# Row-maximum pass of a causal attention taken two heads at a time: paired score banks and a two-deep ring in place of four single banks

## The chip, the cores and the metric

The kernel runs on 1 core of one Trainium2 chip. The metric is device time in microseconds (us) of one execution, lower is better. Engines are named as in the profile: PE is the matmul engine (TensorE), PEld its weight loads, DVE the vector engine, ACT the scalar engine, POOL is GpSimd, SP the sync engine that issues transfers.

## The reference

One transformer layer over one sequence of 4096 positions of width 256, in float32:

```python
q, k = rope(split_heads(x @ Wq.T + bq)), rope(split_heads(x @ Wk.T + bk))   # 16 heads of 16
v = split_heads(x @ Wv.T + bv)
att = softmax(where(tril, q @ k.T / 4, -inf))          # 4096 x 4096, causal, per head
x = layernorm(x + (att @ v merged) @ Wo.T + bo)
h = silu(tlin(x, w1)) * tlin(x, w2)                     # tlin: x @ w.T * scale, ternary w, 1024 wide
h = gelu(tlin(gelu(tlin(h, h1)), h2))
out = layernorm(x + tlin(h, w3))
```

## The kernel before

Four stages follow each other: `project` (q, k, v and rope), `attend`, `widen` and `narrow` (projection, norms and the feed-forward part). Only `attend` is touched by the change.

`attend` works in blocks. A block is a quad of 4 heads and a chunk c of 512 queries (8 chunks, 4 quads, 32 blocks); the chunks go up (c = 0 to 7) in quads 0 and 2 and down in quads 1 and 3, so the sizes of neighbouring blocks differ little. A block is worked on twice.

The row pass finds each query's maximum. A row unit (`row_unit`, L422) is one matmul for 128 queries of one head against up to 512 keys (L436), into one PSUM bank; where the keys reach the diagonal (s == c) its width is 128, 256, 384 or 512 and a second matmul adds the mask (L439). DVE reduces each bank to one maximum per partition (`segment`, L501, the reduction at L506). After the last row unit of a block `finish` (L509) makes five small dependent DVE operations (L513 to L522) out of them, and a "turn" (a matmul with the identity, L430, copied out at L530) puts the maxima along the free dimension. SP stores them and loads them back as three more rows under the stacked q (`store_max`, L385).

The key pass does the attention. A key unit (`key_unit`, L442) is one matmul with keys on partitions (L452; mask at L455), ACT takes the exponential (L559), and for each group of four key units, one per head, `values(g - 1)` multiplies the previous group's exponentials with the values, eight matmul instructions in column tiles of 32 (L471).

On PE everything is one stream written at build time: before each key unit come as many row units as `rows_before_keys` (L263) finds due, so that the row pass stays 28 x 512 score columns ahead of the key pass. While the next block is larger than the present one, more than one row unit goes with each key unit; while it is smaller, fewer. There are 576 groups. The turn of a block stands TURN_LAG = 4 row units after its last one.

The row banks are a ring of RING_R = 4 (`row_ps`, L320), the key banks one of RING_K = 3; with the output bank all 8 banks are in use. PE waits before a row unit until the unit four places earlier has been reduced:

```python
if r >= RING_R:
    pe.wait_ge(rows_taken, r - RING_R + 1)
bank = row_ps[r % RING_R]
```

A wait at a row unit holds everything behind it on PE, the key units and the values matmuls too.

Of the kernel before, what the change touches and what calls it, by code (L numbers as in the profile page):

```python
# [18 lines left out]
F32 = mybir.dt.float32  # L19
# [6 lines left out]
P = 128  # L26
# [5 lines left out]
CH = 512  # L32
NCH = T // CH
TPC = CH // P
NT = T // P
QUAD = 4
# [7 lines left out]
TERMS = [(0, 0), (0, 1), (1, 0), (1, 1), (0, 2), (2, 0)]  # L44
SROWS = HD * len(TERMS)
TURN = -1
TURN_LAG = 4
SLACK = 28 * CH
FIRST_AHEAD = 3
RING_R = 4  # L50
RING_K = 3
RING_P = 4
MASKED = -1e30
# [184 lines left out]
def attend_plan():  # L238

    blocks = []  # L240
    for quad in range(NQUAD):
        blocks += [(quad, c) for c in (range(NCH) if quad % 2 == 0 else reversed(range(NCH)))]
    units = [(n, i, h, s) for n, (_, c) in enumerate(blocks) for i in range(TPC) for h in range(QUAD) for s in range(c + 1)]
    groups = [(n, j) for n, (_, c) in enumerate(blocks) for j in range(TPC * (c + 1))]
    last_unit = {x[0]: k for k, x in enumerate(units)}
    turn_after = {min(k + TURN_LAG, len(units) - 1): n for n, k in last_unit.items()}
    rows = []
    for k, x in enumerate(units):
        rows.append(x)
        if k in turn_after:  # L250
            rows.append((turn_after[k], TURN, 0, 0))
    return blocks, rows, groups


def row_width(c, i, s):
    return CH if s < c else (i + 1) * P


def key_start(c, j):
    return max(0, j * P - c * CH)  # L260


def rows_before_keys(blocks, rows, groups):  # L263

    turn_at = {n: r for r, (n, i, _, _) in enumerate(rows) if i == TURN}
    size = [QUAD * TPC * (c * CH + (TPC + 1) * P // 2) for _, c in blocks]
    total = sum(size)
    before, r, row_cols, key_cols, start = [], 0, 0, 0, 0
    for n, j in groups:
        c = blocks[n][1]  # L270
        for h in range(QUAD):
            if (j, h) == (0, 0):
                start = key_cols
            rise = size[n + 1] if n + 1 < NQUAD * NCH else 0
            goal = min(total, start + size[n] + SLACK + (key_cols - start) * rise // size[n])
            while r < len(rows) and (row_cols < goal or rows[r][1] == TURN):
                m, i, _, s = rows[r]
                row_cols += 0 if i == TURN else row_width(blocks[m][1], i, s)
                r += 1
            assert r > turn_at[n]  # L280
            before.append(r)
            key_cols += CH - key_start(c, j)
    assert r == len(rows)
    return before


def attend(nc, io, qp_d, kp_d, v_d, max_d, o_d):

    blocks, rows, groups = attend_plan()
# [7 lines left out]
    MR = PARTS * QUAD * TPC  # L297

    with ExitStack() as ctx:
# [6 lines left out]
        qst = [sb(f"q_stack{u}", [P, NCH, QUAD, CH], BF16) for u in range(2)]  # L306
        kst = [sb(f"k_stack{u}", [P, QUAD, T], BF16) for u in range(2)]
# [5 lines left out]
        ident = sb("ident", [P, P], BF16)  # L313
        mask = sb("mask", [P, P], BF16)
        segmax = sb("segmax", [P, 2, QUAD * TPC, NCH])
        negmax = sb("negmax", [P, QUAD * TPC])
        maxrest = sb("maxrest", [P, QUAD * TPC])
        maxparts = sb("maxparts", [P, 2, PARTS, QUAD * TPC], BF16)
        maxrows = sb("maxrows", [MR, 2, P], BF16)
        row_ps = [ctx.enter_context(nc.psum_tensor(f"at_row{i}", [P, CH], F32)) for i in range(RING_R)]  # L320
        key_ps = [ctx.enter_context(nc.psum_tensor(f"at_key{i}", [P, CH], F32)) for i in range(RING_K)]
        o_ps = ctx.enter_context(nc.psum_tensor("at_o", [P, CH], F32))

# [8 lines left out]
        rows_taken = sem("rows_taken")  # L332
# [87 lines left out]
        @block.tensor  # L420
        def _(pe):
            def row_unit(r):  # L422

                n, i, h, s = rows[r]
                if r >= RING_R:
                    pe.wait_ge(rows_taken, r - RING_R + 1)
                bank = row_ps[r % RING_R]
                if i == TURN:
                    pe.wait_ge(maxparts_ready, n + 1)
                    nc.tensor.matmul(bank[0:MR, 0:P], maxparts[:, n % 2, :, :].rearrange("p a r -> p (a r)"), ident[:, :],  # L430
                                     start=True, stop=True).then_inc(rows_ready, 1)
                    return
                quad, c = blocks[n]
                u = quad % 2
                w = row_width(c, i, s)
                last = nc.tensor.matmul(bank[:, 0:w], qst[u][0:SROWS, c, h, i * P:(i + 1) * P],  # L436
                                        kst[u][0:SROWS, h, s * CH:s * CH + w], start=True, stop=(s < c))
                if s == c:
                    last = nc.tensor.matmul(bank[:, w - P:w], mask[:, :], ident[:, :], start=False, stop=True)  # L439
                last.then_inc(rows_ready, 1)  # L440

            def key_unit(g, h):  # L442

                n, j = groups[g]
                quad, c = blocks[n]
                u = quad % 2
                m = QUAD * g + h
                q0 = key_start(c, j)
                if m >= RING_K:
                    pe.wait_ge(probs_ready, m - RING_K + 1)  # L450
                bank = key_ps[m % RING_K]
                last = nc.tensor.matmul(bank[:, q0:CH], kst[u][0:SROWS + PARTS, h, j * P:(j + 1) * P],  # L452
                                        qst[u][0:SROWS + PARTS, c, h, q0:CH], start=True, stop=(j < TPC * c))
                if j >= TPC * c:
                    last = nc.tensor.matmul(bank[:, q0:q0 + P], ident[:, :], mask[:, :], start=False, stop=True)  # L455
                last.then_inc(keys_ready, 1)

            def values(g):

                n, j = groups[g]  # L460
                quad, c = blocks[n]
                u = quad % 2
                q0 = key_start(c, j)
                if j == 0 and n > 0:
                    pe.wait_ge(out_taken, n)
                if j == 0 and n % NCH == 0:
                    pe.wait_ge(values_loaded[quad], 16)
                pe.wait_ge(probs_ready, QUAD * (g + 1))
                for h in range(QUAD):
                    at = j * QUAD * VW + h * VW  # L470
                    last = nc.tensor.matmul(o_ps[32 * h:32 * h + 32, q0:CH], vq[u][:, at:at + 32],  # L471
                                            probs[:, g % RING_P, h, q0:CH], start=(j == 0), stop=(g == last_group[n]))
                last.then_inc(probs_used, 1)

            pe.wait_ge(consts_ready, 2)
            pe.wait_ge(pad_ready, 2)
            done = 0
            for g, (n, j) in enumerate(groups):
                for h in range(QUAD):
                    for r in range(done, before[QUAD * g + h]):  # L480
                        m, i, head, s = rows[r]
                        if (i, head, s) == (0, 0, 0):
                            quad, c = blocks[m]
                            if quad == 0:
                                pe.wait_ge(first_loaded[c], 12 * 16)
                            elif m % NCH == 0:
                                pe.wait_ge(stacks_loaded[quad], 30 * 16)
                        row_unit(r)
                    done = before[QUAD * g + h]
                    if j == 0 and h == 0:  # L490
                        if n % NCH == 0 and n < 2 * NCH:
                            pe.wait_ge(ones_ready[n // NCH], 1)
                        pe.wait_ge(max_stored[n % 4], 16 * (n // 4 + 1))
                    key_unit(g, h)
                if g > 0:
                    values(g - 1)
            values(NG - 1)

        @block.vector
        def _(dve):  # L500
            def segment(r):  # L501

                n, i, h, s = rows[r]
                w = row_width(blocks[n][1], i, s)
                dve.wait_ge(rows_ready, r + 1)
                nc.vector.tensor_reduce(segmax[:, n % 2, h * TPC + i, s:s + 1], row_ps[r % RING_R][:, 0:w],  # L506
                                        op=ALU.max, axis=AX.X).then_inc(rows_taken, 1)

            def finish(n):  # L509
# [15 lines left out]
            def take_turn(r):  # L525
                n = rows[r][0]
                dve.wait_ge(rows_ready, r + 1)
                if n >= 2:
                    dve.wait_ge(max_spilled, 16 * (n - 1))
                nc.vector.tensor_copy(maxrows[:, n % 2, :], row_ps[r % RING_R][0:MR, 0:P]).then_inc(rows_taken, 1)  # L530

            dve.wait_ge(consts_loaded, 32)
            nc.vector.tensor_copy(ident[:, :], ident32[:, :]).then_inc(consts_ready, 1)
# [660 lines left out]
```

## Time and profile before

| | |
|---|---|
| median of 3 runs | 3086.63 us (3085.66 to 3089.17) |
| the profiled execution: its time | 3089.17 us |
| the profiled execution: its span, first to last instruction | 3087.4 us |
| attention: first row matmul to last turn | 191.3 to 1825.0 us |
| busy over the span | PE 93%, DVE 67%, ACT 42% |

The time of the profiled execution and its span differ by 1.8 us, which lies around the span. The busy shares are averages over four stages with different limits; what the change is worth has to be read from the attention stage. In the lists the idle time of an engine is put down to what it waited for last.

### The profile page before, as it was taken

How to read it: one execution, taken by the hardware profiler on the slowest of the kernel's cores; microseconds unless marked ns; L12 is line 12 of the kernel's file. 1: busy time of each engine (PE TensorE's matmuls, PEld its weight loads, DVE VectorE, ACT ScalarE, POOL GpSimd, SP SyncE). 2: the span in 40 equal slices, each digit the busy share in tenths (PEclk: the TensorE clock that was granted, in tenths of full speed). 3: DMA queues.
4: the chain of work that ended last, by engine and by line, in shares of the span. 5: the costliest groups of instructions: out<-in, count | busy, mean ns of one | idle time of the engine just before them, and what ended most of it. 6: DMA issues, size and time to landing. Idle time of an engine off the chain costs nothing. (4 is left out here: it accounts for less than half of the span.)

```text
span 3087.4 us, 40615 instructions
## 1 busy us (share of the span) xinstructions
PE 2862.5 (93%) x15648; PEld 1514.1 (49%) x15648; DVE 2063.2 (67%) x3638; ACT 1302.7 (42%) x2545; POOL 95.5 (3%) x122
## 2 busy tenths in 40 slices
PE   8949999999999989999999994699999994999998
PEld 4423333333333323333333332477777773888887
DVE  7979999887776779998877743655444432334333
ACT  0005666777777656667777772111111110010110
POOL 0030200020000200000000000000000000000000
PEclk9969999999999989999999997799999997999999
DMA  5541440034000440000000003211111004111200
GB/s 161 153 91 34 65 54 5 5 48 58 5 5 9 62 58 5 5 4 5 5 5 5 5 12 97 77 55 51 54 54 54 34 31 155 69 41 41 82 14 21
DMA packets 86620, 138.35 MB, mean 45 GB/s; under 512 B 27744, under 2 KB 57312, under 8 KB 83776
## 3 DMA queue, kind: packets, MB, share of 16 engines
q1 hardware_dynamic: 72352, 92.06, 9.2%
q0 software_dynamic: 5472, 23.34, 6.1%
q10 hardware_dynamic: 8640, 20.85, 2.1%
q8 instruction: 101, 1.65, 0.2%
q14 instruction: 55, 0.45, 0.1%
HBM read 85.22 MB, written 50.99 MB: 44 GB/s over the span
## 5 line engine op out<-in xcount | busy, mean ns | idle before, releaser
L506 DVE TENSOR_REDUCE at_segmax<-at_row 128x1 f32<-128x512 f32 (+3 forms) x2304 | 1330.3, 639 | 260.5 <-PE at_row L436 193.2
L559 ACT ACTIVATE at_probs<-at_key 128x512 f32<-128x512 f32 (+3 forms) x2304 | 1136.8, 567 | 546.8 <-PE at_key L452 376.8
L436 PE MATMUL at_row<-at_k_stack,at_q_stack 96*128 96x512 bf16 (+3 forms) x2304 | 814.7, 372 | 33.8 <-POOL at_values L362 28.7
L452 PE MATMUL at_key<-at_q_stack,at_k_stack 99*128 99x512 bf16 (+3 forms) x2304 | 814.3, 366 | 20.8 <-DMA at_q_stack<-maxima 11.7
L471 PE MATMUL at_o<-at_probs,at_values 128*32 128x512 f32 (+2 forms) x4608 | 574.7, 571 | 0.0
L436 PEld LDWEIGHTS at_row<-at_k_stack,at_q_stack 96*128 96x128 bf16 x2304 | 223.5, 99 | 595.1 <-DVE at_segmax L506 406.2
L452 PEld LDWEIGHTS at_key<-at_q_stack,at_k_stack 99*128 99x128 bf16 x2304 | 224.6, 98 | 279.2 <-ACT at_probs L559 129.4
L1012 PE MATMUL na_h<-na_h_h,na_h2w_h 128*128 128x512 f32 x512 | 203.5, 397 | 45.9 <-DVE na_h_l L1065 45.9
L1050 ACT ACTIVATE na_h3f<-na_h,na_hs 128x512 f32<-128x512 f32 x64 | 44.0, 688 | 442.0 <-PE na_h L1012 442.0
L746 PE MATMUL wi_f<-wi_h_h,wi_h1w_h 128*128 128x512 f32 x512 | 207.3, 405 | 10.4 <-DVE wi_h_l L877 10.4
L1012 PE MATMUL na_h<-na_h_h,na_h2w_l 128*128 128x512 f32 x512 | 203.2, 397 | 0.0
L1012 PE MATMUL na_h<-na_h_l,na_h2w_h 128*128 128x512 f32 x512 | 203.1, 397 | 0.0
L746 PE MATMUL wi_f<-wi_h_h,wi_h1w_l 128*128 128x512 f32 x512 | 201.5, 394 | 0.0
L746 PE MATMUL wi_f<-wi_h_l,wi_h1w_h 128*128 128x512 f32 x512 | 200.6, 392 | 0.0
L1072 DVE CAST na_h_h<-na_h3f 128x512 fp32r<-128x512 f32 x64 | 27.3, 427 | 252.4 <-ACT na_h3f L1050 252.4
L809 ACT ACTIVATE wi_h<-wi_f,wi_hs 128x512 f32<-128x512 f32 x64 | 44.0, 688 | 342.4 <-PE wi_f L746 342.3
L471 PEld LDWEIGHTS at_o<-at_probs,at_values 128*32 128x32 f32 x4608 | 91.1, 108 | 185.2 <-ACT at_probs L559 139.2
L824 DVE RECIPROCAL wi_recip<-wi_p 128x512 f32<-128x512 f32 x32 | 107.3, 3352 | 93.9 <-PE wi_p L721 93.9
L746 PE MATMUL wi_f<-wi_x1t_h,wi_w_h 128*128 128x512 f32 x256 | 101.6, 397 | 34.1 <-DVE wi_h1w_l L891 34.1
L1012 PEld LDWEIGHTS na_h<-na_h_h,na_h2w_h 128*128 128x128 f32 x512 | 96.6, 189 | 69.4 <-issue 46.3
L439 PE MATMUL at_row<-at_ident,at_mask 128*128 128x128 bf16 x512 | 115.5, 227 | 0.0
L746 PEld LDWEIGHTS wi_f<-wi_h_h,wi_h1w_h 128*128 128x128 f32 x512 | 96.8, 189 | 37.9 <-issue 13.3
(108 smaller groups left out, 2520.9 us busy)
## 6 DMA issues: line engine op xcount, KB each, us to landing
hidden<-wi_h SPq DMA_DIRECT2D x64, 256.0 KB, 2.0
na_h2f<-hidden SPq DMA_DIRECT2D x8, 2048.0 KB, 8.6
at_q_stack<-q_parts POOLq DMA_DIRECT2D x72, 128.0 KB, 23.7
at_k_stack<-k_parts POOLq DMA_DIRECT2D x18, 512.0 KB, 28.4
outputs<-at_outs SPq DMA_DIRECT2D x32, 256.0 KB, 2.0
wi_o<-outputs SPq DMA_DIRECT2D x8, 1024.0 KB, 5.9
q_parts<-pr_parts SPq DMA_DIRECT2D x48, 128.0 KB, 1.9
k_parts<-pr_parts SPq DMA_DIRECT2D x48, 128.0 KB, 2.3
```

The source lines that it names most:

```text
L436: last = nc.tensor.matmul(bank[:, 0:w], qst[u][0:SROWS, c, h, i * P:(i + 1) * P], kst[u][0:SROWS, h, s * CH:s * CH + w], start=True, stop= ...
L439: last = nc.tensor.matmul(bank[:, w - P:w], mask[:, :], ident[:, :], start=False, stop=True)
L452: last = nc.tensor.matmul(bank[:, q0:CH], kst[u][0:SROWS + PARTS, h, j * P:(j + 1) * P], qst[u][0:SROWS + PARTS, c, h, q0:CH], start=True, ...
L471: last = nc.tensor.matmul(o_ps[32 * h:32 * h + 32, q0:CH], vq[u][:, at:at + 32], probs[:, g % RING_P, h, q0:CH], start=(j == 0), stop=(g = ...
L506: nc.vector.tensor_reduce(segmax[:, n % 2, h * TPC + i, s:s + 1], row_ps[r % RING_R][:, 0:w], op=ALU.max, axis=AX.X).then_inc(rows_taken, 1)
L559: nc.scalar.activation(probs[:, g % RING_P, h, q0:CH], key_ps[m % RING_K][:, q0:CH], ACT.Exp).then_inc(probs_ready, 1)
L746: last = nc.tensor.matmul(bank[:, :], w[a][:, k, cols], act_in[b](k), start=(n == 0), stop=(n == 3 * pieces_k - 1))
L809: nc.scalar.activation(h2[:, k % 2, :], fb[k % 4][:, :], ACT.Gelu, scale=hs[:, k:k + 1]).then_inc(hid_taken, 1)
L824: nc.vector.reciprocal(recip[:, q % 2, :], pb[q % 2][:, :]).then_inc(den_taken, 1)
L1012: last = nc.tensor.matmul(hb[k % 4][:, :], h2w[a][:, c, cols], h2[b][:, c, :], start=(m == 0), stop=(m == 3 * FK - 1))
L1050: nc.scalar.activation(h3f[:, k % 2, :], hb[k % 4][:, :], ACT.Gelu, scale=hs[:, k:k + 1]).then_inc(hid_taken, 1)
L1072: nc.vector.tensor_copy(h3[0][:, k, :], h3f[:, k % 2, :]).then_inc(h3_high, 1)
```

## The change

A row unit becomes two heads: the list of units counts pairs p of heads (h = 2p and 2p + 1), each unit makes the two heads' matmuls (and masks) one after the other into the two halves of one PSUM tensor of 2 x 512, and signals once. DVE reduces both halves with one instruction that writes two maxima. The ring is 2 such double banks in place of 4 single ones, the same PSUM. The turn stands 2 pairs after the block's last one, and the column count of the order doubles per unit.

```diff
-TURN_LAG = 4
+TURN_LAG = 2
-RING_R = 4
+RING_R = 2
...
-    units = [(n, i, h, s) for n, (_, c) in enumerate(blocks) for i in range(TPC) for h in range(QUAD) for s in range(c + 1)]
+    pairs = [(n, i, p, s) for n, (_, c) in enumerate(blocks) for i in range(TPC) for p in range(2) for s in range(c + 1)]
...
-                row_cols += 0 if i == TURN else row_width(blocks[m][1], i, s)
+                row_cols += 0 if i == TURN else 2 * row_width(blocks[m][1], i, s)
...
-        row_ps = [ctx.enter_context(nc.psum_tensor(f"at_row{i}", [P, CH], F32)) for i in range(RING_R)]
+        row_ps = [ctx.enter_context(nc.psum_tensor(f"at_row{i}", [P, 2, CH], F32)) for i in range(RING_R)]
...
-                last = nc.tensor.matmul(bank[:, 0:w], qst[u][0:SROWS, c, h, i * P:(i + 1) * P],
-                                        kst[u][0:SROWS, h, s * CH:s * CH + w], start=True, stop=(s < c))
-                if s == c:
-                    last = nc.tensor.matmul(bank[:, w - P:w], mask[:, :], ident[:, :], start=False, stop=True)
+                for b in range(2):
+                    h = 2 * p + b
+                    last = nc.tensor.matmul(bank[:, b, 0:w], qst[u][0:SROWS, c, h, i * P:(i + 1) * P],
+                                            kst[u][0:SROWS, h, s * CH:s * CH + w], start=True, stop=(s < c))
+                    if s == c:
+                        last = nc.tensor.matmul(bank[:, b, w - P:w], mask[:, :], ident[:, :], start=False, stop=True)
                 last.then_inc(rows_ready, 1)
...
+                x = 2 * p * TPC + i
                 dve.wait_ge(rows_ready, r + 1)
-                nc.vector.tensor_reduce(segmax[:, n % 2, h * TPC + i, s:s + 1], row_ps[r % RING_R][:, 0:w],
+                nc.vector.tensor_reduce(segmax[:, n % 2, x:x + TPC + 1:TPC, s], row_ps[r % RING_R][:, :, 0:w],
                                         op=ALU.max, axis=AX.X).then_inc(rows_taken, 1)
```

## Rows read from the trace of the kernel before

**Rows 1.** The page: span, busy time, and 40 slices of the span (77 us each).
```profile
span 3087.4 us, 40615 instructions
PE 2862.5 (93%) x15648; PEld 1514.1 (49%) x15648; DVE 2063.2 (67%) x3638; ACT 1302.7 (42%) x2545; POOL 95.5 (3%) x122
...
PE   8949999999999989999999994699999994999998
...
DVE  7979999887776779998877743655444432334333
...
PEclk9969999999999989999999997799999997999999
```

**Rows 2.** Busy time by stretch of the attention; PEclk is the granted clock.
```profile
191.00:236.00 45.00, 35.01 (x148) 14.52 (x149) 43.76 (x88) 4.95 (x10) 13.89 (x2) 0.60 0.24 54
...
300.00:640.00 340.00, 337.65 (x2079) 113.77 (x2077) 314.19 (x555) 234.96 (x469) 16.20 (x31) 1.00 0.21 30
640.00:1000.00 360.00, 358.27 (x2301) 120.96 (x2300) 272.69 (x507) 265.90 (x543) 16.17 (x31) 1.00 0.19 27
...
1118.00:1140.00 22.00, 21.07 (x130) 7.15 (x125) 20.03 (x42) 12.03 (x25) 0.00 (x0) 0.92 0.01 3
1140.00:1200.00 60.00, 59.03 (x387) 20.89 (x380) 56.63 (x104) 40.38 (x83) 0.00 (x0) 1.00 0.03 11
```

**Rows 3.** Waits of PE between 300 and 1060 us: total, times, longest.
```profile
PE at_row L430 <- DVE at_segmax L506: 2.5, 5, 1.0
PE at_key L452 <- ACT at_probs L559: 1.6, 7, 0.4
PE at_row L436 <- DVE at_segmax L506: 1.0, 5, 0.2
```

**Rows 4.** One group on the timeline: start, duration, instruction [idle before, releaser].
```profile
499.80 0.39 PE L436 MATMUL at_row<-at_k_stack,at_q_stack 96*128 96x512 bf16 x1
...
500.02 0.38 PE L452 MATMUL at_key<-at_q_stack,at_k_stack 99*128 99x512 bf16 x1
...
500.22 2.48 DVE L506 TENSOR_REDUCE at_segmax<-at_row 128x1 f32<-128x512 f32 x4 [0.20 <-PE at_row L436]
...
500.50 2.06 ACT L559 ACTIVATE at_probs<-at_key 128x512 f32<-128x512 f32 x4 [0.95 <-PE at_key L452]
...
501.33 0.38 PE L452 MATMUL at_key<-at_q_stack,at_k_stack 99*128 99x512 bf16 x1
...
501.64 1.07 PE L471 MATMUL at_o<-at_probs,at_values 128*32 128x512 f32 x8
...
502.64 0.39 PE L436 MATMUL at_row<-at_k_stack,at_q_stack 96*128 96x512 bf16 x1
```

**Rows 5.** Groups by line and shape: count, busy us, mean ns, idle before.
```profile
L506 DVE TENSOR_REDUCE at_segmax<-at_row 128x1 f32<-128x512 f32 x1920 | 1215.0, 683 | 213.8 <-PE at_row L436 193.2 <-PE at_row L439 13.5
L559 ACT ACTIVATE at_probs<-at_key 128x512 f32<-128x512 f32 x1920 | 1010.4, 603 | 459.6 <-PE at_key L452 376.8 <-PE at_key L455 80.2
...
L506 DVE TENSOR_REDUCE at_segmax<-at_row 128x1 f32<-128x128 f32 x128 | 35.2, 282 | 10.8 <-PE at_row L439 10.4
...
L513 DVE TENSOR_REDUCE at_negmax<-at_segmax 128x16 f32<-128x128 f32 x4 | 1.1, 286 | 0.1
```

**Rows 6.** The end of a block's row pass and its turn, on the timeline.
```profile
1171.12 0.24 DVE L513 TENSOR_REDUCE at_negmax<-at_segmax 128x16 f32<-128x80 f32 x1
...
1172.02 0.17 DVE L522 TENSOR_TENSOR at_maxparts<-at_maxrest,at_maxparts 128x16 bf16<-128x16 f32 x1
1172.11 1.28 DVE L506 TENSOR_REDUCE at_segmax<-at_row 128x1 f32<-128x512 f32 x2
...
1172.85 0.24 PE L430 MATMUL at_row<-at_ident,at_maxparts 128*48 128x128 bf16 x1 [0.97 <-DVE at_segmax L506]
```

**Rows 7.** All waits of the turn's matmul, by what the engine sat idle for.
```profile
L430 PE MATMUL at_row<-at_ident,at_maxparts 128*48 128x128 bf16 x32 | 7.7, 240 | 18.6 <-DVE at_segmax L506 16.7 <-DVE at_maxparts L522 1.9
```

**Rows 8.** Waits between 1060 and 1140 us.
```profile
PE at_key L452 <- DMA at_q_stack<-maxima: 11.7, 1, 11.7
```

More of the change, by code:

```diff
@@ L242, in attend_plan @@
         blocks += [(quad, c) for c in (range(NCH) if quad % 2 == 0 else reversed(range(NCH)))]
-    units = [(n, i, h, s) for n, (_, c) in enumerate(blocks) for i in range(TPC) for h in range(QUAD) for s in range(c + 1)]
+    pairs = [(n, i, p, s) for n, (_, c) in enumerate(blocks) for i in range(TPC) for p in range(2) for s in range(c + 1)]
     groups = [(n, j) for n, (_, c) in enumerate(blocks) for j in range(TPC * (c + 1))]
-    last_unit = {x[0]: k for k, x in enumerate(units)}
-    turn_after = {min(k + TURN_LAG, len(units) - 1): n for n, k in last_unit.items()}
+    last_pair = {x[0]: k for k, x in enumerate(pairs)}
+    turn_after = {min(k + TURN_LAG, len(pairs) - 1): n for n, k in last_pair.items()}
     rows = []
-    for k, x in enumerate(units):
+    for k, x in enumerate(pairs):
         rows.append(x)
@@ L276, in rows_before_keys @@
             while r < len(rows) and (row_cols < goal or rows[r][1] == TURN):
-                m, i, _, s = rows[r]
-                row_cols += 0 if i == TURN else row_width(blocks[m][1], i, s)
+                m, i, p, s = rows[r]
+                row_cols += 0 if i == TURN else 2 * row_width(blocks[m][1], i, s)
                 r += 1
@@ L422, in row_unit @@
             def row_unit(r):
-                n, i, h, s = rows[r]
+                n, i, p, s = rows[r]
                 if r >= RING_R:
@@ L429, in row_unit @@
                     pe.wait_ge(maxparts_ready, n + 1)
-                    nc.tensor.matmul(bank[0:MR, 0:P], maxparts[:, n % 2, :, :].rearrange("p a r -> p (a r)"), ident[:, :],
+                    nc.tensor.matmul(bank[0:MR, 0, 0:P], maxparts[:, n % 2, :, :].rearrange("p a r -> p (a r)"), ident[:, :],
                                      start=True, stop=True).then_inc(rows_ready, 1)
@@ L480, in _ @@
                     for r in range(done, before[QUAD * g + h]):
-                        m, i, head, s = rows[r]
-                        if (i, head, s) == (0, 0, 0):
+                        m, i, p, s = rows[r]
+                        if (i, p, s) == (0, 0, 0):
                             quad, c = blocks[m]
@@ L501, in segment @@
             def segment(r):
-                n, i, h, s = rows[r]
+                n, i, p, s = rows[r]
                 w = row_width(blocks[n][1], i, s)
+                x = 2 * p * TPC + i
                 dve.wait_ge(rows_ready, r + 1)
-                nc.vector.tensor_reduce(segmax[:, n % 2, h * TPC + i, s:s + 1], row_ps[r % RING_R][:, 0:w],
+                nc.vector.tensor_reduce(segmax[:, n % 2, x:x + TPC + 1:TPC, s], row_ps[r % RING_R][:, :, 0:w],
                                         op=ALU.max, axis=AX.X).then_inc(rows_taken, 1)
@@ L529, in take_turn @@
                     dve.wait_ge(max_spilled, 16 * (n - 1))
-                nc.vector.tensor_copy(maxrows[:, n % 2, :], row_ps[r % RING_R][0:MR, 0:P]).then_inc(rows_taken, 1)
+                nc.vector.tensor_copy(maxrows[:, n % 2, :], row_ps[r % RING_R][0:MR, 0, 0:P]).then_inc(rows_taken, 1)
             dve.wait_ge(consts_loaded, 32)
```

## The prediction

> **What bounds the kernel now.** I read the page's slices first: PE stands at 9 or more tenths through the attention while DVE swings between 7 and 9 [rows 1]. Two engines that full could each be the limit, so the next view is the table by stretch: from 300 to 640 us, chunks going up, PE is busy 337.65 of 340 us and DVE 314.19; from 640 to 1000, chunks going down, PE 358.27 of 360 and DVE only 272.69 [rows 2]. A busy PE may still hide short gaps, so I looked at PE's waits: in the 760 us from 300 to 1060 they sum to 5.1 us [rows 3]. So PE's stream sets the pace, DVE does not. One group on the timeline shows what the stream costs: a row or key matmul of 512 columns starts 0.22 us after the one before (499.80, 500.02), and from the last key unit to the next group's first row unit is 1.31 us (501.33 to 502.64), that is its own 0.22 and 1.09 for the values matmuls [rows 4]. A group with four row units so takes 8 x 0.22 + 1.09 = 2.85 us, in which DVE needs 2.4. Only at small chunks, 191 to 236 us (DVE 43.76 of 45) and again around 1120, is DVE the limit [rows 2].
>
> **What the change does, part by part.**
>
> PE's work stays: the same matmuls and masks, in another order. Nothing is added that PE must stream, so its price is in waits alone.
>
> DVE's reductions: 2304 become 1152 of double width. The trace has no 2 x 512 reduction. From 128 to 512 columns one grows from 282 to 683 ns, 1.044 ns a column [rows 5]; 512 more give 683 + 535 = 1218 ns. Writing several rows costs nothing visible: the reduction of 128 elements to 16 results takes 286 ns, that to 1 result 282 [rows 5]. Back to back, four take 2.48 us [rows 4], so the spacing is (2.48 - 0.68) / 3 = 0.60, and 0.08 of each lies under the next; a pair's spacing is 1.22 - 0.08 = 1.14 in place of 1.20. DVE so gives up 0.06 x 1152 = 70 us of work, nearly all of it under a PE that is the limit. Where DVE is the limit (some 110 us before 300 and the stretch about 1060 to 1140), 5% of at most 150 us is 8; the turns there take part back, so I count -4. Bounds of the reduction: streaming alone, 1.07 us, and two full ones, 1.37.
>
> The Trainium skill, "Advanced Engine Details and Errata", section The Read-Write Bubble, says that the latency shows between instructions and advises tiles of 512 or 1024 elements. "VectorE: DVE Perf Modes", section The TRN2 errata, prices a PSUM read at 120 cycles plus its elements at 0.96 GHz: an estimate of 125 ns saved a pair, 144 us of DVE time in all, twice what the rows give. Both speak for the change, and for the sum neither matters, as DVE is not the limit.
>
> The ring: this is where it costs. Before, a row matmul is followed by its reduction 0.42 us later (499.80 to 500.22, [rows 4]); it ends 0.68 later, and a PE waiting for it starts 0.06 after that (1172.11 + 0.68 = 1172.79; the turn starts at 1172.85, [rows 6]). A bank returns after 1.16 us and the fourth row unit later comes at 0.88 at the very earliest, usually after 1.7. Now a pair is ready only when its second matmul is: 0.22 + 0.42 + 1.22 + 0.06 = 1.92 us from its start until the pair after next may start. The list of the new order can be written out from `rows_before_keys`. Of 575 groups after the first, 447 hold two pairs or fewer; their ring is covered, since two pairs later lies beyond the values matmuls (at least 0.88 + 0.44 + 1.09). In the others a third pair falls in the same group. Without turns, there are 76 groups in which it comes seven slots of 0.22 after the first (rr k rr k k rr k, 1.54 us) and 32 in which it comes six slots after (1.32). PE is short by 0.38 and 0.60: 76 x 0.38 + 32 x 0.60 = 48. After that pair the values matmuls let DVE catch up, so each group pays by itself. A narrow diagonal pair shortens the first and the natural distance alike, I leave it at 47. Nearly all of it lies in the stretches with chunks going up (300 to 640, 1140 to 1480). Eleven groups hold four pairs or more, at the small chunks where DVE was the limit; I count nothing there. Bounds: with reductions of 1.07 the sum is 31, with 1.37 it is 63, and then DVE's own spacing (1.29 x 2.6 pairs = 3.4 us a group against PE's 3.2) adds up to 25.
>
> The turns: a block's last reduction is followed by `finish`, about 1.05 us (1171.12 to 1172.11, and the gap before it), then the first unit of the next block must be reduced before the turn may start; there the turn waited 0.97 us [rows 6], and all turns together 18.6 [rows 7]. Now the distance needed from the last pair's start to the turn is 0.22 + 0.12 (masks) + 0.42 + 1.22 + 1.05 + 1.22 + 0.06 = 4.3 us, in place of 2.95 between the same points. Set against the distance that PE's own work gives in both lists, the 29 later turns are short by 27 us in place of 9, and the row unit behind each, which needs the second pair reduced, by 12 in place of 6. That is +24, between +18 (if the second term is covered) and +34 (if DVE comes to the last pair a third of a us late). Behind each such wait stand key units and values, so ACT idles too.
>
> The key ring: two key units now follow each other more often. An exponential starts 0.48 us after its matmul (500.02 to 500.50, [rows 4]) and takes 0.60 [rows 5]; with 0.06 for the release, the key unit three later may come at 1.14, and in patterns like k k rr k k it would come at 1.10. Of those there are 175 groups. 0.02 each, +3, between nothing (if ACT starts 0.42 after, as DVE does) and 0.04 each, +7.
>
> One relief: at 1098 us PE sat 11.7 us waiting for the stored maxima [rows 8]. What PE loses between 1050 and 1087 shortens that wait if the transfer ends when it did; -4, between 0 and the whole 11.7.
>
> **Sum**: 47 + 24 - 4 + 3 - 4 = +66 on the profiled execution's 3089.2, 3155; that one is 2.5 above the median, so 3153.
>
> **The rivals.**
>
> DVE relief decides (faster). If the 1.92 us don't bite, because third pairs find their bank free, what is left is the DVE-limited stretches: -12 at most, 3075. It decides if a pair's bank returns within 1.3 us, which even the 1.07 us bound doesn't allow (1.77). For it: DVE at 314 of 340 us [rows 2]. Against it: 5 us of waits in 760 [rows 3]. 7%.
>
> The waits are absorbed (no change): gaps that the model of a busy PE hides, or the next groups' slack. The time would be 3087, or 3075 to 3093. Against it: PE has no slack in either list, and streams without a gap in the group shown [rows 4]. 5%.
>
> The clock. Where PE waited more, its granted clock was lower: 0.92 from 1118 to 1140 with PE busy 21.07 of 22, 0.60 from 191 to 236 with 35.01 of 45, and 1.00 from 300 to 640 with 337.65 of 340 [rows 2]. The waits I forecast leave PE some 5 to 8% idle in 680 us of rising chunks. If the clock falls to 0.92 there, it is at its lower level (1.2 GHz in place of 2.4) for 16% of the time and loses 8%: +54, 3207. The Trainium skill, "TensorE: Matmul & The Clock Gate", section A second HAM failure mode: psum-queue depth-cycling, describes just this: short idles between groups that cycle PSUM banks make the clock swing. Against it: single idles of 0.4 to 1.3 us each, and a turn wait of 0.97 at 1172 stands in a stretch at 1.00 [rows 2, 6]. 13%.
>
> DVE becomes the limit: with 1.37 us reductions, +63 + 25 + 34 less the 5 of the rest, 3204. 5%, as the row with 16 results shows no price for them.
>
> The main case has 70%, its own range 3118 to 3190.
>
> **How the numbers follow.** About 0.2%, 6 us, is what can be told from no change. Faster 0.07, same 0.05, slower 0.88. The range from 3105 to 3197 leaves out faster and same (12) and the far end of the two dear cases (about 9).
>
> **What would show it.** PE's waits from 300 to 1060 rise from 5 to about 45 us, almost all at `at_row` L436 released by `at_segmax`, at 0.4 and 0.6 us each, more than 50 in number between 300 and 640 and few from 640 to 1000. The reduction 2 x 512 takes 1.22 us. Turn waits reach about 1 us each. The attention ends about 60 us later and the stages behind it keep their 1240 us. Wrong it is if the bank returns sooner than 1.9 us, if the clock row falls, or if the wait for the maxima at 1098 grows instead of shrinking.

## The result, and the profile after

The changed kernel takes 3158.33 us (median of 4 runs, 3155.8 to 3160.52) against 3086.14 for the one before (4 runs): a ratio of 1.0232 with a 95% interval of 1.0215 to 1.025. It is 72 us slower; forecast were 3153 and +66.

The page of the changed kernel: span, busy time, slices of 79 us.

```profile
span 3156.6 us, 39463 instructions
PE 2880.8 (91%) x15648; PEld 1507.6 (48%) x15648; DVE 1997.0 (63%) x2486; ACT 1327.8 (42%) x2545; POOL 95.7 (3%) x122
...
PE   8948999999999989999999996499999995899998
...
PEclk9959999999999989999999998699999997899999
```

DVE has 66 us less to do (2063.2 to 1997.0, forecast 70), PE the same 15648 matmuls, and the span is 69.2 us longer. The two rows of PEclk are nearly the same [rows 1], and the mean granted clock was 0.964 and is 0.962; but the third slice, the beginning of the attention, shows 5 in place of 6. From 191 to 300 us, first the kernel before, then the changed one:

```profile
191.00:300.00 109.00, 95.81 (x518) 35.30 (x519) 103.82 (x204) 42.21 (x83) 13.89 (x2) 0.80 0.16 39
```
```profile
191.00:300.00 109.00, 88.97 (x471) 32.81 (x471) 91.00 (x106) 36.33 (x74) 14.32 (x3) 0.75 0.16 36
```

The granted clock there was 0.80 and is 0.75, some 11 us more at the lower of its two levels. At half the clock PE loses at most half of the time, so this can cost 5 us at most. Over the whole attention it stands at the lower level for 67 us before and 84 after, which can cost 9 us at most.

Busy time by stretch of the changed kernel (columns as in [rows 2]; the first rising stretch of chunks, the falling one behind it, the second rising one; DVE is the third engine's column, PEclk the third number from the end):

```profile
300.00:659.00 359.00, 342.18 (x2059) 111.08 (x2059) 300.30 (x290) 238.74 (x461) 16.27 (x31) 0.99 0.21 30
659.00:1081.00 422.00, 412.22 (x2687) 139.32 (x2685) 288.26 (x316) 312.00 (x633) 16.23 (x31) 1.00 0.17 24
...
1180.00:1511.00 331.00, 316.23 (x1908) 102.25 (x1910) 277.39 (x270) 222.27 (x430) 0.00 (x0) 0.99 0.02 5
```

PE was idle for 2.4 of 340 us while chunks went up [rows 2]; now it is idle for 16.8 of 359 and 14.8 of 331. PE's own waits in the changed kernel from 300 to 660 us say for whom:

```profile
PE at_row L438 <- DVE at_segmax L509: 11.4, 35, 0.7
PE at_row L430 <- DVE at_segmax L509: 4.5, 5, 1.2
PE at_key L454 <- ACT at_probs L562: 0.8, 4, 0.2
```

In [rows 3], over twice that stretch, the row unit had waited 1.0 us in 5 places. One place on the timeline of the changed kernel:

```profile
521.86 0.60 PE L438 MATMUL at_row<-at_k_stack,at_q_stack 96*128 96x512 bf16 x2
...
522.30 0.60 PE L454 MATMUL at_key<-at_q_stack,at_k_stack 99*128 99x512 bf16 x2
522.50 3.15 DVE L509 TENSOR_REDUCE at_segmax<-at_row 128x2 f32<-128x1024 f32 x3 [0.53 <-PE at_row L438]
...
523.01 0.22 PE L441 MATMUL at_row<-at_ident,at_mask 128*128 128x128 bf16 x1
523.78 0.11 PEld L438 LDWEIGHTS at_row<-at_k_stack,at_q_stack 96*128 96x128 bf16 x2 [0.78 <-DVE at_segmax L509]
523.78 0.60 PE L438 MATMUL at_row<-at_k_stack,at_q_stack 96*128 96x512 bf16 x2 [0.55 <-DVE at_segmax L509]
524.01 0.32 PEld L454 LDWEIGHTS at_key<-at_q_stack,at_k_stack 99*128 99x128 bf16 x2
```

The first pair starts at 521.86, its reduction at 522.50, 0.64 later; it takes 1.22; the third pair starts at 523.78, 1.92 us after the first, the figure of the forecast to the hundredth. The mask ahead of it had started at 523.01 and would have let it start at 523.07 (an estimate, 0.06 being the usual distance behind a mask): 0.71 lost, more than the 0.60 of the forecast, as the second pair here is only 256 columns wide. The key units behind it (524.01) wait too, though their banks are free.

The wide reduction and the turn, by line and shape, as in [rows 5] and [rows 7]:

```profile
L509 DVE TENSOR_REDUCE at_segmax<-at_row 128x2 f32<-128x1024 f32 x960 | 1142.1, 1222 | 321.6 <-PE at_row L438 289.8 <-PE at_row L441 29.0
...
L430 PE MATMUL at_row<-at_ident,at_maxparts 128*48 128x128 bf16 x32 | 7.8, 244 | 28.5 <-DVE at_segmax L509 25.8 <-DVE at_maxparts L525 2.5
```

1222 ns against the 1218 worked out; the turn's waits rose from 18.6 to 28.5.

The idle time in these views begins only where the modelled end of a matmul (0.38 us) lies, although the next could start after 0.22, so it shows 0.16 less per wait than is lost. To close the account I took from the traces every distance between the starts of two matmuls that follow each other in the attention, subtracted the 10th percentile of the distances of that kind and width in the same trace, and put the excess down to the later one. In us:

| late start of | before | after | single banks | half columns | turn lag 4 | third pair last |
|---|---|---|---|---|---|---|
| row units | 30.0 | 82.9 | 40.0 | 21.6 | 101.2 | 54.4 |
| turns | 20.1 | 26.6 | 18.7 | 13.9 | 9.0 | 27.4 |
| key units | 38.5 | 40.9 | 43.2 | 45.8 | 46.8 | 52.0 |
| all, masks and values too | 95.0 | 158.4 | 108.0 | 85.4 | 164.8 | 141.6 |

From before to after that is 63 of the 69 us. The measure is good to some 5 us: it depends on which distances are put together, and at the lower clock it counts a matmul's longer streaming as lateness too.

Where the time goes is better counted by blocks than by stretches of time, as the changed kernel falls ever further behind. Both kernels run the same 2304 key units in the same order. Against the kernel before, and from the first row matmul, the changed one starts the key pass of block 3 11.9 us later, that of block 8 31.9, of block 16 38.5, of block 19 40.1, of block 24 60.4, and ends 67.8 us later. So the rising blocks of chunks 3 to 7 cost 20.0 and 20.3 us, the two falling quads 6.6 and 7.4, the small chunks at the start 11.9, and those in the middle 1.6, with a relief of 4.8 at the stored maxima already taken off. Of the row units' 53 us some 35 lie in the rising blocks, 6 in the falling quads and 12 or 13 at the small chunks of blocks 0 to 2 and 16 to 18.

### The profile page after: what moved, and what is told of

The parts are those of the page before. It is cut to its first block and busy times, and to the rows that moved or that the text cites. A ratio compares the mean times of both kernels' runs of the same rounds, so it can differ in the third digit from the quotient of the medians.

```text
span 3156.6 us, 39463 instructions
## 1 busy us (share of the span) xinstructions
PE 2880.8 (91%) x15648; PEld 1507.6 (48%) x15648; DVE 1997.0 (63%) x2486; ACT 1327.8 (42%) x2545; POOL 95.7 (3%) x122
## 5 line engine op out<-in xcount | busy, mean ns | idle before, releaser
L509 DVE TENSOR_REDUCE at_segmax<-at_row 128x2 f32<-128x1024 f32 (+3 forms) x1152 | 1263.6, 1133 | 392.5 <-PE at_row L438 289.8
L562 ACT ACTIVATE at_probs<-at_key 128x512 f32<-128x512 f32 (+3 forms) x2304 | 1161.3, 564 | 589.8 <-PE at_key L454 399.1
L438 PE MATMUL at_row<-at_k_stack,at_q_stack 96*128 96x512 bf16 (+3 forms) x2304 | 679.8, 371 | 74.5 <-DVE at_segmax L509 45.0
L454 PE MATMUL at_key<-at_q_stack,at_k_stack 99*128 99x512 bf16 (+3 forms) x2304 | 728.7, 367 | 20.0 <-ACT at_probs L562 12.6
L454 PEld LDWEIGHTS at_key<-at_q_stack,at_k_stack 99*128 99x128 bf16 x2304 | 216.7, 97 | 512.8 <-ACT at_probs L562 321.2
L438 PEld LDWEIGHTS at_row<-at_k_stack,at_q_stack 96*128 96x128 bf16 x2304 | 197.5, 99 | 460.2 <-DVE at_segmax L509 230.1
L874 DVE SCALAR_TENSOR_TENSOR wi_gated<-wi_f,wi_s,wi_silu 128x512 f32<-128x512 f32 x64 | 48.0, 751 | 98.5 <-ACT wi_silu L807 98.5
## 6 DMA issues: line engine op xcount, KB each, us to landing
at_k_stack<-k_parts POOLq DMA_DIRECT2D x18, 512.0 KB, 28.5
```

Source lines behind the costliest of these rows:

```text
L438: last = nc.tensor.matmul(bank[:, b, 0:w], qst[u][0:SROWS, c, h, i * P:(i + 1) * P], kst[u][0:SROWS, h, s * CH:s * CH + w], start=True, st ...
L509: nc.vector.tensor_reduce(segmax[:, n % 2, x:x + TPC + 1:TPC, s], row_ps[r % RING_R][:, :, 0:w], op=ALU.max, axis=AX.X).then_inc(rows_take ...
L562: nc.scalar.activation(probs[:, g % RING_P, h, q0:CH], key_ps[m % RING_K][:, q0:CH], ACT.Exp).then_inc(probs_ready, 1)
L874: nc.vector.scalar_tensor_tensor(out=gated[:, k % 2, :], in0=fb[2 * (k % 2) + 1][:, :], scalar=s2[:, k:k + 1], in1=silu[:, k % 2, :], op0= ...
```

## The experiments

Two theories. **A, the ring**: a double bank is ready late and comes back late, PE meets it at a third pair and at turns. **B, the order**: bursts of two row matmuls and two key units cost the time, whatever the banks are.

**Single banks with the new order.** Same list of pairs, but a ring of four single banks, each with its own signal and reduction (`bank_of` waits until the bank four places earlier has been reduced).

```diff
-RING_R = 2
+RING_R = 4
...
                 for b in range(2):
...
+                    bank = bank_of(at[r] + b)
...
-                last.then_inc(rows_ready, 1)
+                    last.then_inc(rows_ready, 1)
...
+                for b in range(2):
+                    k = at[r] + b
+                    x = (2 * p + b) * TPC + i
...
+                    nc.vector.tensor_reduce(segmax[:, n % 2, x, s:s + 1], row_ps[k % RING_R][:, 0:w],
+                                            op=ALU.max, axis=AX.X).then_inc(rows_taken, 1)
```

> The new order (two heads' row matmuls one after the other, two pairs ahead of the turn) with the old banks: a ring of four single banks, each signalled, reduced by itself (0.68 us) and given back by itself. Theory A, the ring: the loss comes from a double bank returning 1.92 us after its pair starts; here a bank returns 1.16 us after its own matmul, so nearly all of the 72 us comes back: 3085 to 3100 us. Rival B, the order: bursts of two row and two key matmuls cost the time (through the key banks and ScalarE): 3140 to 3160 us.

3099.89 us, ratio to before 1.0040 (1.0027 to 1.0054), just inside A's range: 58 of the 72 us come back, and not nearly all. The order alone costs 13 us (10 at row units, 5 at key units by the table), the double banks the other 58. So B is real, but it is the small part.

**Half of the columns reduced.** The changed kernel with a shorter reduction.

```diff
-                nc.vector.tensor_reduce(segmax[:, n % 2, x:x + TPC + 1:TPC, s], row_ps[r % RING_R][:, :, 0:w],
+                nc.vector.tensor_reduce(segmax[:, n % 2, x:x + TPC + 1:TPC, s], row_ps[r % RING_R][:, :, 0:w // 2],
```

> The changed kernel, but VectorE reduces only the first half of the columns of either bank; the other half is left out of the maxima, so the output is not the reference's. The reduction takes about 0.69 us in place of 1.22 and the double bank returns after 1.39 us. Theory A: the third pair at 1.54 us is covered, that at 1.32 is 0.07 short; VectorE is no longer the limit at small chunks either: 3070 to 3095 us. Rival B, the order: 3140 to 3160 us. If the reduction's length only mattered through the turns: about 3135.

3075.06 us, 0.9963 (0.9949 to 0.9977). Order, PE's work and number of instructions are those of the changed kernel; only the length of the reduction is not, and all of the loss is gone, and 11 us more. Those 11 come at the start: PE begins block 3 10.6 us earlier than in the kernel before, and from 191 to 300 us its granted clock is 0.89 in place of 0.80.

**Three quarters.** The same with `0:3 * w // 4`.

> The changed kernel, but VectorE reduces the first three quarters of either bank's columns; the last quarter is left out of the maxima. The double bank returns after 1.66 us in place of 1.92. The ring theory is a threshold: a third pair at 1.54 us is 0.12 short and one at 1.32 is 0.34 short, 76 x 0.12 + 32 x 0.34 = 20 us in place of 48, and small chunks gain half of what they did with half the columns: 3105 to 3120 us. If time went in proportion to the reduction's length only (straight line between 3158 and 3075): 3117.

3106.04 us, 1.0062 (1.0048 to 1.0076). The reduction of 768 columns and those of the half and the whole, one row of each kernel's table by shape:

```profile
L509 DVE TENSOR_REDUCE at_segmax<-at_row 128x2 f32<-128x768 f32 x960 | 892.0, 956 | 505.8 <-PE at_row L438 451.1 <-PE at_row L441 46.2
```
```profile
L509 DVE TENSOR_REDUCE at_segmax<-at_row 128x2 f32<-128x512 f32 x960 | 661.5, 693 | 690.7 <-PE at_row L438 622.9 <-PE at_row L441 63.1
```

693, 956 and 1222 ns give 3075, 3106 and 3158 us: the first 263 ns cost 31, the next 266 cost 52. It bends as a threshold does. The forecasts of A (3105 to 3120) and of a straight line (3117) do not lie far apart, so the place of the waits says more than the total. The 76 and 32 third pairs of the prediction can be found one by one in the traces: with three quarters the 76 start late by 0.10 us in the mean and the 32 by 0.31 (worked out: 0.12 and 0.34), in the changed kernel by 0.29 and 0.48 (0.38 and 0.60), with half by less than 0.02 and by 0.12 (0 and 0.07). The waits of PE's row unit from 300 to 660 us, counted from the modelled ends, go from none (half) over 2.8 us in 9 places to 11.4 in 35. The row for three quarters:

```profile
PE at_row L438 <- DVE at_segmax L509: 2.8, 9, 0.4
```

**Two reductions, one return.** The changed order and double banks, but two reductions of one bank; both start after the pair, the pair is given back after the second.

```diff
-                nc.vector.tensor_reduce(segmax[:, n % 2, x:x + TPC + 1:TPC, s], row_ps[r % RING_R][:, :, 0:w],
-                                        op=ALU.max, axis=AX.X).then_inc(rows_taken, 1)
+                for b in range(2):
+                    x = (2 * p + b) * TPC + i
+                    last = nc.vector.tensor_reduce(segmax[:, n % 2, x, s:s + 1], row_ps[r % RING_R][:, b, 0:w],
+                                                   op=ALU.max, axis=AX.X)
+                last.then_inc(rows_taken, 1)
```

> The changed kernel with its order and its two double banks, but two reductions of one bank each per pair, after both matmuls, and the double bank given back after the second. If it is the joint wait and joint return that cost, this is as slow as the changed kernel or a little slower (return after 0.22 + 0.42 + 0.60 + 0.68 + 0.06 = 1.98 us): 3158 to 3175 us. If the wide instruction itself is to blame: near 3100, as with single banks.

3169.10 us, 1.0269 (1.0255 to 1.0283). So the wide instruction is no burden, it saves 11 us; the joint signal and joint return are. Against the run with single banks, which has the same order and the same reductions, the joint handling costs 69 us.

**The turn later**, `TURN_LAG = 4` pairs.

> The changed kernel with the turn four pairs after the block's last one in place of two. Only the turns' own waits can go. The prediction had 24 us for them, the trace of the changed kernel shows the turn's start late by 27 us in all against 20 before: if the turns hold what the prediction said, 3130 to 3138 us; by the trace, some 10 us at most come back, 3145 to 3156; if the wait at the ring simply moves to the next row unit, 3158.

3160.49 us, 1.0238 (1.0224 to 1.0252), the changed kernel's time. The turn's waits fall from 28.5 to 7.9:

```profile
L430 PE MATMUL at_row<-at_ident,at_maxparts 128*48 128x128 bf16 x32 | 7.7, 240 | 7.9 <-DVE at_segmax L509 5.5 <-DVE at_maxparts L525 2.5
```

but the row units are late by 101.2 in place of 82.9. While DVE does `finish` it frees no bank, and PE stops at whatever comes when the ring is full; the turn was only the one standing there. This is how I read the two sums: what left the turns (18 us) is what the row units took on (18 us).

**The third pair last.** In each group with three pairs they stand ahead of the first key unit, ahead of the third, and behind the fourth.

```diff
+                first, end = done, before[QUAD * g + QUAD - 1]
+                spread = g > 0 and end - first == 3 and all(rows[r][1] != TURN for r in range(first, end))
                 for h in range(QUAD):
...
+                    rows_until(first + (1, 1, 2, 2)[h] if spread else before[QUAD * g + h])
...
                     key_unit(g, h)
+                rows_until(end)
                 if g > 0:
                     values(g - 1)
```

> The changed kernel, but in each group with three pairs they stand before the first key unit, before the third, and behind the fourth, ahead of the values matmuls. Third pair then comes 1.76 us after the first, 0.16 short in place of 0.38 or 0.60: 108 x 0.16 = 17 us in place of 48, so 3127 us (3120 to 3135). If the order's bursts or the turns were the cause: 3150 to 3165.

3139.40 us, 1.0175 (1.0161 to 1.0189): 19 us back, not 31, outside the range given. The row units gave nearly what was worked out (82.9 to 54.4, 28 us), but key units are late by 11 more: 5 in the wait for the stored maxima (6.9 to 11.8), and 5 in the rising blocks, where most of the groups with two pairs of adjacent key units stand. This part is theory B's.

**Three banks in the kernel before**, `RING_R = 3`, to see whether the same arithmetic holds for single banks.

> The kernel before with a ring of three single row banks in place of four. A bank returns after 1.16 us (0.42 + 0.68 + 0.06); set against the distance between a row unit and the third one behind it in its own list, 300 units outside the turns are short by 36 us in all (18 of them at chunks 0 to 2, where VectorE is the limit in part). So 3110 to 3130 us. If a ring of three covers as well as one of four: 3087.

3140.44 us, 1.0175 (1.0161 to 1.0189), above the range by 10. Row units are late by 66 us more, turns by 14 less. The direction holds, the size does not: the rising blocks of chunks 3 to 7 alone cost 40 us, where 18 were worked out for all but the small chunks. A sum from distances alone leaves out that DVE may still be busy with an earlier bank when the next is ready; with DVE at 314 of 340 us there [rows 2] that is the likely reason, but no run shows it by itself.

**The kernel before with its turn eight units later.**

> The kernel before with its turn eight row units after the block's last one in place of four. Its turns start late by 20 us in all, 8 of them the first turn's own. If the wait is for finish() and the one reduction behind it, up to 10 us go: 3076 to 3083 us. If a full ring in front of finish() holds PE anyway, no change.

3089.67 us, 1.0010 (1.0001 to 1.0019). Nothing gained: turns 20.1 to 3.2 us late, row units 30.0 to 43.7, the same shift as in the changed kernel.

**The stored maxima.** Apart from the change, the wait at 1098 us [rows 8] is one of the longest single waits of PE in the attention. GpSimd's loads for the fourth quad fall on the turns of small blocks. Three runs of the kernel before issue these loads later. The diff is that of the second, which waits for the maxima of block 18; the first waits for block 17, the third for block 21:

```diff
                 pool.wait_ge(probs_used, last_group[(quad - 1) * NCH - 1] + 1)
+                if quad == 3:
+                    pool.wait_ge(max_stored[(2 * NCH + 2) % 4], 16 * ((2 * NCH + 2) // 4 + 1))
```

> The kernel before; GpSimd issues the loads for the fourth quad only when the maxima of block 17 are back in the stack, so that these small transfers don't queue behind 8 MB. The 11.7 us wait of the key unit at 1098 us and the lower clock behind it go: 3072 to 3078 us. If the transfer's delay has another cause: 3087.

3086.65 us, 1.0001 (0.9992 to 1.0010); these maxima were back before the loads began, and nothing moved.

> The kernel before; GpSimd issues the loads for the fourth quad when the maxima of block 18 are back, the block whose first key unit waits at 1098 us (its store was issued at 1069.81, its load back at 1082.96, while the 8 MB moved). Waiting for block 17, as tried, let the load start at the same time as ever. The 11.7 us wait and some 17 us at half clock behind it go: 3068 to 3078 us. If the loads are then late for the fourth quad or another wait takes its place: 3080 to 3090.

3085.03 us, 0.9999 (0.9990 to 1.0008). The wait moved to the next block:

```profile
PE at_key L454 <- DMA at_q_stack<-maxima: 10.7, 1, 10.7
```

> The kernel before; the loads for the fourth quad are issued when the maxima of block 21 are back (about 1235 us), where the next turn is some 70 us away and the loads take about 45. After block 18 the same wait of 10.7 us had only moved to block 19, whose turn then met the loads. Now no turn meets them: the 11.7 us and part of the lower clock behind them go, 3066 to 3077 us. If the loads are late for the fourth quad's first row unit (about 1474 us) or a wait appears elsewhere: 3080 to 3090.

3071.47 us, 0.9954 (0.9940 to 0.9968): faster than both kernels, by 14 and 87 us. PE gains 11.5 us at the key unit that had waited and 3.7 in the rest of that block; from 1085 to 1240 us its granted clock is 0.99 in place of 0.93. All of PE's waits between 1060 and 1500 us in that run:

```profile
PE at_row L432 <- DVE at_segmax L508: 3.6, 6, 1.4
PE at_row L438 <- DVE at_segmax L508: 1.0, 4, 0.4
PE at_key L454 <- ACT at_probs L561: 0.4, 2, 0.2
```

## Why the prediction was right, and where its terms were off

What bounds the kernel: PE's stream, right. DVE got 66 us less work and nothing came of it; even the run with half the columns, DVE far from any limit, gains only 11 us on the kernel before. The first rival's 3075 us is that run's time, but not for its reason: it asked for a bank back within 1.3 us and counted 0.06 us less work a pair, and the run gives 1.39 (0.22 + 0.42 + 0.69 + 0.06) and 0.53 less, part of which comes back through a higher granted clock.

The reduction's price: 1218 forecast, 1222 measured. The return time: 1.92 and 1.92.

Third pairs: forecast 47 us, measured 38 at the same 108 pairs (22 at the 76, 15.5 at the 32). Both means, 0.29 and 0.48, are below the 0.38 and 0.60 worked out. The places come near: the list has 34 of its 48 us in the rising blocks of chunks 3 to 7, 8 at small chunks and 6 in the falling quads, and the traces have 28, 7 and 2 there. "Nearly all of it in the stretches with chunks going up" said more than the list does, and so did "more than 50" waits between 300 and 640 us, where the list has 38 and the view shows 35.

Small chunks: forecast a gain of 4 and nothing for the eleven groups with four pairs and more. This step is wrong. Those groups alone are late by 11 us, and blocks 0 to 2 end 11.9 us later than before. Where DVE is nearly the limit the double ring isn't neutral. From 191 to 236 us DVE is busy for 37.02 us in place of the 43.76 of [rows 2], which is more than the 5% that a wide reduction saves; PE is busy for less, and at a clock of 0.50 in place of 0.60:

```profile
191.00:236.00 45.00, 31.14 (x115) 12.37 (x116) 37.02 (x46) 2.56 (x5) 14.32 (x3) 0.50 0.28 53
```

The row may be read so: a values group holds PE for 1.09 us, and two pairs are less stock for DVE than four single banks that are written and returned one by one. How much of the 11.9 us is this and how much the clock (at most 5) no run separates.

Turns: forecast +24, the mis-sized term on the high side. At the turns themselves 6.5 us were added (9.9 by the view of waits), and at the four pairs behind each block's last one some 4 more than at the eight units there before: 10 in all. The run with the later turn shows that the wait isn't the turn's own: it moves to the row units when the turn does.

The order: the key ring was given 3 us; the key units are late by 2.4 us more although 4.8 of their wait for the maxima went, so 7. The order as a whole costs 13 with single banks, 10 of them at row units: there nearly all the lateness in the groups with three pairs is at the second bank of a pair, asked for 0.22 us after the first.

The relief at the stored maxima, -4: the wait went from 11.7 to 6.9, -4.8.

The clock: the rival did not come in the rising chunks, for which it was priced. 45 late starts of row units and turns from 300 to 660 us, most of 0.4 us and the rest up to 1.1, left the granted clock there at 0.99. It came in small at the start of the attention (0.80 to 0.75), which the prediction gave no term; its sign of being wrong, a falling clock row, is met there. The Trainium skill, "TensorE: Matmul & The Clock Gate", section A second HAM failure mode: psum-queue depth-cycling, describes a swinging clock from short idles between groups; this trace, with PE idle for 5% of the stretch in many short pieces, shows next to nothing of it (0.99 where the kernel before had 1.00).

So the mechanism was right for most of the loss, and that the total came out within 5 us is partly luck: third pairs (47 against 38) and turns (24 against 10) were too large, small chunks (-4 against some +11, the third pairs there left out) and the key units (3 against 7) too small, and the errors cancel. That the joint signal and return cause most of the loss is shown by three runs (single banks, half columns, two reductions), and the third pairs as the main place by the one-by-one count. In the list of what should show, PE's waits from 300 to 1060 were put at 45 us; the view has 26, in part because it counts from the modelled ends.

## What to carry to other kernels

A ring's depth is not its bytes: compare the time from the first write of a buffer until it may be written again with the distance to the instruction that needs it, at the densest place of the order and not on average. Joining two buffers under one signal adds the second's fill and the second's drain to the first's return; here that turned 1.16 us into 1.92 and a saving of 66 us on an engine that wasn't the limit into a loss of 72. When a wait goes away after a small edit and the time stays, look which instruction now stands in front of the same full ring.

## What the runs showed of the hardware that was not expected

A small transfer beside a large load waits for a long time. SP issues the store of the maxima, waits until it has landed, and then issues the load back. With GpSimd's loads of the fourth quad moving, the two issues are 13.07 us apart in the changed kernel (1110.49 to 1123.56); a block earlier, ahead of the loads, 1.37 (1082.64 to 1084.01):

```profile
1082.64 0.33 SPq L388 DMA_DIRECT2D maxima<-at_maxrows  x1
1084.01 0.26 SPq L392 DMA_DIRECT2D at_q_stack<-maxima  x1
...
1110.49 0.33 SPq L388 DMA_DIRECT2D maxima<-at_maxrows  x1
1123.56 0.26 SPq L392 DMA_DIRECT2D at_q_stack<-maxima  x1
```

That the loads are the cause is shown by the run that issues them after block 21: the wait is gone there, and it had moved with them when they were issued after block 18.

And a reduction over two PSUM banks with two results runs at the slope of one over one bank (1222 ns for 1024 columns, 683 for 512). The second bank and the second result together cost no more than 10 ns: 512 columns in two banks take 693 ns, in one bank 683.
